# Two attentions and two routed FFNs: block rows turned two blocks ahead, stores ahead of loads in the residual stages, 16 gather places, and a mask added by TensorE

**Trace summary.** How to read it: one execution, slowest core, us unless ns; L and a number is a source line. 1 busy time by engine, 2 the same in 40 slices (tenths; PEclk the granted TensorE clock), 3 DMA queues, 4 the chain that set the end, 5 groups by cost and what they waited for, 6 DMA issues and landing times.

```text
span 2757.2 us, 44858 instructions; the slowest of 8 cores (2741.8 to 2757.2 us)
## 1 busy us (share of the span) xinstructions
PE 2324.4 (84%) x13492; PEld 1000.2 (36%) x13492; DVE 1467.0 (53%) x2676; ACT 1175.4 (43%) x1448; POOL 637.2 (23%) x757
## 2 busy tenths in 40 slices
PE   5799999998777998888887987777679988888896
PEld 2322222222233444444433432222334444444442
DVE  4666666666465552223228845677756622323277
ACT  2188889889712113444421115555221134444300
POOL 2100000000021013444436520000130034444355
PEclk9999999999999999999998999997789999999998
DMA  6432323222267246656457741000374176645477
GB/s 149 100 54 46 48 47 53 49 39 45 56 201 151 39 121 215 188 161 181 154 157 204 201 125 16 16 9 1 105 214 80 31 214 203 207 148 168 144 241 251
DMA packets 120898, 332.91 MB, mean 121 GB/s; under 512 B 31200, under 2 KB 31456, under 8 KB 115808
## 3 DMA queue, kind: packets, MB, share of 16 engines
q0 software_dynamic: 71568, 202.51, 31.8%
q1 hardware_dynamic: 49104, 127.54, 13.9%
HBM read 505.07 MB, written 109.05 MB: 223 GB/s over the span
## 4 chain that ended last, share of the span: by engine, by line
PE 55%; ACT 12%; DVE 11%; DMA 10%; issue 10%; DVEq 0%; ACTq 0%; POOL 0%; SPq 0%; POOLq 0%
PE PP L783 10%; PE PP L744 10%; PE PP L515 7%; ACT XGT L837 5%; PE PP L572 5%; PE PP L551 5%; PE PP L818 5%; DMA x<-xt 5%; PE PP L421 4%; PE PP L391 4%; ACT E L614 3%; DVE rcp L713 2%; DVE xt L444 2%; DMA G<-yd,slot_i 2%; ACT Y L861 2%
## 5 line engine op out<-in xcount | busy, mean ns | idle before, releaser
L614 ACT ACTIVATE E<-PP,bias 128x1024 bf16<-128x1024 f32 (+1 forms) x608 | 644.5, 1110 | 181.7 <-PE PP L551 171.1
L744 PE MATMUL PP<-XT,SGU 128*128 128x512 bf16 x2048 | 481.0, 384 | 9.4 <-DVE HH L1074 5.0
L783 PE MATMUL PP<-SL,XGT 128*128 128x512 bf16 x1280 | 306.1, 382 | 117.8 <-ACT XGT L837 111.9
L515 PE MATMUL PP<-XT,wqk 128*128 128x512 bf16 x1024 | 309.9, 402 | 41.2 <-DVE nmax L670 19.1
L572 PE MATMUL PP<-E,ones 128*64 128x512 bf16 (+1 forms) x1216 | 254.2, 412 | 78.4 <-ACT num L629 38.1
L1082 DVE TENSOR_TENSOR hb<-sil,PP 128x256 bf16<-128x256 bf16 x160 | 67.4, 421 | 464.9 <-ACT sil L843 464.9
L744 PEld LDWEIGHTS PP<-XT,SGU 128*128 128x128 bf16 x2048 | 194.3, 99 | 219.3 <-issue 25.6
L551 PE MATMUL PP<-Q,K 64*128 64x512 bf16 (+2 forms) x1376 | 244.4, 371 | 12.4 <-ACT E L614 9.0
L1148 POOL DMA_INDIRECT SL<-wbf,wrow_i x160 | 160.5, 1003 | 400.0 <-PE PP L773 361.4
L391 PE MATMUL PP<-SDW,HH 128*128 128x512 bf16 x1024 | 229.4, 385 | 9.1 <-DVE xt L438 5.3
L713 DVE RECIPROCAL rcp<-den 128x128 f32<-128x128 f32 x256 | 226.1, 922 | 12.3 <-ACT num L629 6.5
(11 more groups left out here) (162 smaller groups left out, 2729.2 us busy)
## 6 DMA issues: line engine op xcount, KB each, us to landing
yd<-Y SPq DMA_DIRECT2D x160, 256.0 KB, 2.1
wbf<-wexp POOLq DMA_DIRECT2D x48, 512.0 KB, 5.6
x<-xt SPq DMA_DIRECT2D x48, 512.0 KB, 5.3
xt<-x SPq DMA_DIRECT2D x48, 512.0 KB, 4.7
xt<-xin SPq DMA_DIRECT2D x32, 512.0 KB, 4.6
SGU<-sgu POOLq DMA_DIRECT2D x32, 512.0 KB, 6.0
xnd<-xn SPq DMA_DIRECT2D x32, 256.0 KB, 3.9
SDW<-sd POOLq DMA_DIRECT2D x32, 256.0 KB, 16.8
```

Of the source, the lines that this page charges most:

```text
L515: mm = e.matmul(P[bank], wqk[p % 2][:, w0:w0 + 128], XT[:, cc * S + qc * QC:cc * S + qc * QC + QC], start=(cc == 0), stop=(cc == CC - 1))
L614: e.activation(E[n % 4][:].rearrange("p (h q) -> p h q", h=2)[:, :, lo:QC], PP[n % 2][:].rearrange("p (h q) -> p h q", h=2)[:, :, lo:QC], ...
L744: mm = e.matmul(P[b + m // 8], SGU[hc % 2][:, m * 128:m * 128 + 128], XT[:, cc * S + qc * QC:cc * S + qc * QC + QC], start=(cc == 0), stop ...
L783: mm = e.matmul(P[4 + i % 2], XGT[i % 2][:, cc * 128:cc * 128 + 128], SL[i % 4][:, cc * 512:cc * 512 + 512], start=(cc == 0), stop=(cc == 7))
```

**Starting point.**

| what | before |
|---|---|
| time, median of 3 runs | 2755.82 us |
| profiled execution, its own time | 2759.12 us |
| its span, slowest core | 2757.2 us (cores 2741.8 to 2757.2) |
| PE busy (TensorE matmul) | 2324.4 us, 84% |
| DVE busy (VectorE) | 1467.0 us, 53% |
| ACT busy (ScalarE) | 1175.4 us, 43% |
| POOL busy (GpSimd) | 637.2 us, 23% |
| DMA, mean over the span | 121 GB/s |
| mean granted TensorE clock | 0.957 of full speed |

**Reference program.**

```python
x = x + attn_a(layernorm(x))   # rope; softmax over all keys, then coefficients above the diagonal set to 0
x = x + ffn(layernorm(x))      # shared expert (2048 wide) + 4 of 16 experts (256 wide) for each token
x = x + attn_b(layernorm(x))   # softmax(scores + mask), mask: key j seen from i only if i - 256 <= j <= i
x = x + ffn(layernorm(x))      # the same weights as the first FFN
```

**Change tried.** In attention b the mask is no longer multiplied into the exponentials by VectorE but added to the scores by TensorE, as a product of the identity with a table of 0 and -30000, over the column ranges in `CUT`. The chain for the bias has four links instead of five, placed in the middle of projection units, each link in the PSUM bank that the unit at work does not use. In the FFN the rows of block i+2 are turned after the shared work of block i, instead of those of block i+1 before it. The first three expert weight loads are issued before the wait for the token lists, the shared down weights in pairs between the loads of the shared gate and up weights, and the routing weights are computed before the block tables. In the residual stages the store of tile t is issued before the load of tile t+2. The sums of the second FFN gather into 16 places instead of 5. Some scratch tiles get new addresses to allow this.

```diff
--- before
+++ after
@@ -78,7 +78,7 @@
-            mb[:, j * QC + lo:j * QC + hi] = ((off >= 0) & (off <= WINDOW)).astype(BF)
+            mb[:, j * QC + lo:j * QC + hi] = np.where((off >= 0) & (off <= WINDOW), 0.0, -30000.0).astype(BF)
@@ -98,6 +98,9 @@
+CUT = (((0, 256), (384, 512)), ((128, 384),), ((0, 128), (256, 512)))
+
+
@@ -126,11 +129,14 @@
-            yield "mm", (p, u, 0, 8)
+            yield "mm", (p, u, 0, 4)
+            if p and u < 4:
+                yield "chain", (p - 1, u)
+            yield "mm", (p, u, 4, 8)
-        if p == 0:
-            for i in range(5):
+        if ahead == 1:
+            for i in range(4):
@@ -158,18 +164,19 @@
-        if p + 1 < CC and n < total:
-            if a and k >= 54 and k % 2 == 0:
-                yield "chain", (p + 1, (k - 54) // 2)
-            if not a and k < 5:
-                yield "chain", (p + 1, k)
-        if not a and p + ahead < CC and n < total:
-            lo, hi = 64 * k // 12, 64 * (k + 1) // 12
-            for m in range(lo, hi):
-                yield "mm", (p + ahead, m // 8, m % 8, m % 8 + 1)
-                if m % 8 == 7:
-                    for i in range(3):
-                        yield "rope", (p + ahead, m // 8, i)
+        if a and p + 1 < CC and n < total and k >= 54 and k % 2 == 0 and k < 62:
+            yield "chain", (p + 1, (k - 54) // 2)
+        if not a and n < total:
+            if p + ahead < CC:
+                for m in range(64 * k // 12, 64 * (k + 1) // 12):
+                    if m % 8 == 4 and m < 32:
+                        yield "chain", (p + 1, m // 8)
+                    yield "mm", (p + ahead, m // 8, m % 8, m % 8 + 1)
+                    if m % 8 == 7:
+                        for i in range(3):
+                            yield "rope", (p + ahead, m // 8, i)
+            elif p + 1 < CC and k % 2 == 0 and k < 8:
+                yield "chain", (p + 1, k // 2)
@@ -260,13 +267,14 @@
+    G16 = [at(f"G16_{i}", (128, H), BF16, 32 + 2 * i) for i in range(16)]
@@ -317,6 +326,13 @@
+    def row_slot(q):
+
+        if q < 64:
+            return G[q % 5], ts[f"g{q % 5}"], 16 * (q // 5 + 1)
+        k = (q - 64) % 16
+        return G16[k], ts[f"g{k}"], 16 * ((q - 64) // 16 + 1 + len([m for m in range(64) if m % 5 == k]))
+
@@ -330,32 +346,36 @@
             e.wait_ge(fs["bd"], (ph // 2) * 80)
             e.wait_ge(fs["ys0"], (ph // 2) * 640)
             e.wait_ge(fs["ys1"], (ph // 2) * 640)
-        for t in range(NT + 2):
+
+        def load(t):
             n = 16 * ph + t
-            if t < NT:
-                k = n % 3
-                if n >= 3:
-                    if n - 3 >= 16:
-                        e.wait_ge(ts[f"xs{k}"], 16 * stored(n - 3))
-                    if n - 3 < 64:
-                        e.wait_ge(ts["xns"], n - 2)
-                if ph >= 2:
-                    e.wait_ge(ts[f"xs{(n - 16) % 3}"], 16 * stored(n - 16))
-                src = xres[ph - 1] if ph else xres[0]
-                e.dma_start(out=xt[k][:], in_=src[t * 128:(t + 1) * 128, :]).then_inc(ts[f"xl{k}"], 16)
-            if t >= 2:
-                m = n - 2
+            k = n % 3
+            if n >= 3:
+                if n - 3 >= 16:
+                    e.wait_ge(ts[f"xs{k}"], 16 * stored(n - 3))
+                if n - 3 < 64:
+                    e.wait_ge(ts["xns"], n - 2)
+            if ph >= 2:
+                e.wait_ge(ts[f"xs{(n - 16) % 3}"], 16 * stored(n - 16))
+            src = xres[ph - 1] if ph else xres[0]
+            e.dma_start(out=xt[k][:], in_=src[t * 128:(t + 1) * 128, :]).then_inc(ts[f"xl{k}"], 16)
+
+        load(0)
+        load(1)
+        for t in range(NT + 1):
+            n = 16 * ph + t
+            if ph and t < NT:
                 if ph in (1, 3):
-                    e.wait_ge(ts["ad"], m - 15)
-                if ph in (2, 4):
-                    e.wait_ge(ts["cm"], 64 * (ph // 2 - 1) + 4 * (t - 2) + 4)
-                if ph:
-                    e.dma_start(out=xres[ph][(t - 2) * 128:(t - 1) * 128, :],
-                                in_=xt[m % 3][:]).then_inc(ts[f"xs{m % 3}"], 16)
-                if ph in (1, 3):
-                    e.wait_ge(ts["xns"], m + 1)
-                    e.dma_start(out=xnd[ph // 2][(t - 2) * 128:(t - 1) * 128, :],
-                                in_=xn[m % 2][:]).then_inc(ts[f"xd{m % 2}"], 16)
+                    e.wait_ge(ts["ad"], n - 15)
+                else:
+                    e.wait_ge(ts["cm"], 64 * (ph // 2 - 1) + 4 * t + 4)
+                e.dma_start(out=xres[ph][t * 128:(t + 1) * 128, :], in_=xt[n % 3][:]).then_inc(ts[f"xs{n % 3}"], 16)
+            if ph in (1, 3) and t:
+                e.wait_ge(ts["xns"], n)
+                e.dma_start(out=xnd[ph // 2][(t - 1) * 128:t * 128, :],
+                            in_=xn[(n - 1) % 2][:]).then_inc(ts[f"xd{(n - 1) % 2}"], 16)
+            if t + 2 < NT:
+                load(t + 2)
 
     def tensor_tiles(e, ph):
         if ph == 0:
...
@@ -440,8 +460,9 @@
-                        e.wait_ge(ts[f"g{q % 5}"], 16 * (q // 5 + 1))
-                        e.scalar_tensor_tensor(x, G[q % 5][:], w4[:, 4 * t + k:4 * t + k + 1], x,
+                        rows, sem, count = row_slot(q)
+                        e.wait_ge(sem, count)
+                        e.scalar_tensor_tensor(x, rows[:], w4[:, 4 * t + k:4 * t + k + 1], x,
@@ -518,26 +539,25 @@
-                if i == 0:
+                bank = 6 + (i + (not a)) % 2
+                if i < 2:
-                    for z in range(2):
-                        fill(6 + z, s["cr"], 2 * p + z + 1)
-                        for j in range(4):
-                            mm = e.matmul(P[6 + z][32 * j:32 * j + 32, :], sel32,
-                                          sq[:, z * S + j * QC:z * S + j * QC + QC],
-                                          start=True, stop=True, tile_position=(0, 32 * j))
-                        mm.then_inc(s["cn"], 1)
+                    fill(bank, s["cr"], 2 * p + i + 1)
+                    for j in range(4):
+                        mm = e.matmul(P[bank][32 * j:32 * j + 32, :], sel32, sq[:, i * S + j * QC:i * S + j * QC + QC],
+                                      start=True, stop=True, tile_position=(0, 32 * j))
+                    mm.then_inc(s["cn"], 1)
-                    fill(6, s["cx"], p + 1)
-                    e.transpose(P[6][0:2, 0:128], nmax[:], identf).then_inc(s["ct"], 1)
-                elif i == 4:
+                    fill(bank, s["cx"], p + 1)
+                    e.transpose(P[bank][0:2, 0:128], nmax[:], identf).then_inc(s["ct"], 1)
+                else:
-                    fill(7, s["bia"], p + 1)
-                    e.matmul(P[7][:, 0:1], neg16[:], nred[:], start=True, stop=True).then_inc(s["cbm"], 1)
+                    fill(bank, s["bia"], p + 1)
+                    e.matmul(P[bank][:, 0:1], neg16[:], nred[:], start=True, stop=True).then_inc(s["cbm"], 1)
@@ -550,7 +570,15 @@
-                                      start=(lo == segs[0][1]), stop=(hi == QC))
+                                      start=(lo == segs[0][1]), stop=(a and hi == QC))
+                if not a:
+                    if n == 0:
+                        e.wait_ge(s["cs"], 16)
+                    cuts = [(max(lo, segs[0][1]), hi) for lo, hi in CUT[kind] if hi > segs[0][1]]
+                    for lo, hi in cuts:
+                        for h in range(2):
+                            mm = e.matmul(P[b + h][:, lo:hi], identb, maskb[:, kind * QC + lo:kind * QC + hi],
+                                          start=False, stop=(hi == cuts[-1][1]))
@@ -563,7 +591,7 @@
-                if kind != "full" and kind != "ones":
+                if kind == "diag":
@@ -795,11 +820,12 @@
         e.wait_ge(s["mu"], o["mu"] + LEAD)
         e.wait_ge(s["tok"], o["tok"] + 3)
         turn(0)
+        turn(1)
         gate_up(0)
         for i in range(NBLK):
-            if i + 1 < NBLK:
-                turn(i + 1)
             unit(LEAD + i // 4, 4 * (i % 4), 4 * (i % 4) + 4)
+            if i + 2 < NBLK:
+                turn(i + 2)
             e.wait_ge(s["hm"], o["hm"] + i + 1)
             if i:
                 e.wait_ge(s["he"], o["he"] + i)
@@ -847,10 +873,11 @@
         for U in range(LEAD):
             silu(U)
         turned(0)
+        turned(1)
         gate(0)
         for i in range(NBLK):
-            if i + 1 < NBLK:
-                turned(i + 1)
+            if i + 2 < NBLK:
+                turned(i + 2)
             if i % 4 == 2:
                 silu(LEAD + i // 4)
             if i + 1 < NBLK:
...
@@ -1126,11 +1152,23 @@
         o = {n: f * v for n, v in TOTAL.items()}
         ph = 2 * f + 1
         e.wait_ge(ts["pr"], 16 * ph)
-        for hc in range(16):
-            e.dma_start(out=SD[:, hc * H:hc * H + H], in_=ap["sd"][hc]).then_inc(s["sdl"], 16)
+
+        def block_weights(i):
+            b = (i % NSEQ) * SEQ + i // NSEQ
```

(79 more changed lines are left out.)

**Estimate beforehand.** The prediction took in-order TensorE to set the pace in the routed blocks. Savings of 60 + 28 + 22 + 10 + 6 = 126 us gave 2630 us, range 2570 to 2695; faster 0.93, within 0.2% 0.03, slower 0.04.

**Outcome.** Run time went down by 4.0%.

The change took the kernel from 2756.99 us to 2649.44 us (medians of four runs each); the ratio of its runs to those of before is 0.9599, 95% interval 0.9569 to 0.963.

What follows compares the result with a forecast made beforehand.

Steps and rivals of the forecast that it cites:

- The sum of the forecast, 126 us: Whole kernel: 60 blocks, 28 residual stages, 22 second attention, 10 earlier weights, 6 gather places; 126 us saved.
- Attention b, forecast 22 us: Second attention: spreading the maxima chain and freeing VectorE of the mask saves net 22 us.
- 50 us of waits less 28 us for the mask: Second attention: about 50 of TensorE's 34 and 38 us waits go; the mask's 61,440 columns cost TensorE 28 us.
- Routed blocks, forecast 60 us net: Both FFNs' routed blocks: turning two blocks ahead saves 110 us; late gathers give some back; net 60 us saved.
- 55 forecast: Routed blocks: no more gate/up wait for ScalarE's copy, 0.7 us in each of 79 blocks; 110 us over two FFNs.
- 1 to 3 us for each of some 15 loads of a new expert: Routed blocks: some 15 new-expert weight loads per FFN delay gathers and give back 1 to 3 us each.
- a turn needs its rows a block sooner, and behind a new expert's weights a gather is late: Routed blocks: rows needed about 7 us after issue; a gather behind a new expert's weights has taken 13.06 us.
- Residual stages, forecast 28 us: Two residual stages before the FFNs: stores issued first let two overlap; 28 us saved for both.
- 4.8 us per tile: Residual stages before the FFNs: loads, TensorE and traffic then hold a tile near 4.8 us, against 5.7 per store before.
- Earlier weights, forecast 10 us: First FFN: earlier expert weights and shared weights save about 10 us.
- Last stage, forecast -6 us: End of the kernel: 16 gather places for VectorE's sums save about 6 us.
- VectorE runs nearly without gaps, so more gather places give a little: End of the kernel: VectorE's sums run nearly without gaps, so 16 gather places give only about 6 us.

**Why the prediction was right, and where it was off.**

The forecast was 2630 us (2570 to 2695), faster; measured were 2649.44 us against 2756.99 before. The main cause of the outcome is attention b, 58.4 of the 128.7 us that a median core gained; the routed blocks gave 46.9 and the two residual stages ahead of the FFNs 26.9 us. The sum of the forecast, 126 us, was met by a median core, but by terms of other sizes than forecast. That they add up so nearly is luck: attention b brought 36 us more, while the blocks brought 13, the earlier weights 8 and the last stage 15 us less.

Attention b, forecast 22 us, measured 58.4. The mechanism was named: TensorE waited for the chain that finds the maxima and, behind VectorE's long queue, for ScalarE's copies of each group's sums. With the mask alone put back on VectorE the stage took 300.5 us, with the chain alone put back 310.8 us, with both changes 275.0 us, before 333.4 us; the chain's spread is worth 33 to 36 us, the mask's move 23 to 26 us. The mis-sized step is the balance "50 us of waits less 28 us for the mask". The 28 were right: with VectorE masking in both kernels, adding TensorE's mask made TensorE busy for 28.8 us more on core 0. The waits were sized too low: on core 0 TensorE's idle time in the stage fell from 88 to 23 us, by 66. And a term was missing: all other matmuls became shorter, by some 21 us (244.7 busy us before, against 252.3 less 28.8), as the mean granted clock of the stage rose from 0.84 to 0.97; a matmul of the projections took 416 ns in the mean before and 381 with the change. 66 less 29 plus 21 makes the 58. The busy time goes with the clock: where the mask alone was put back TensorE ran the same matmuls as before, for 241.0 us at a mean clock of 0.87 on core 1 and for 226.1 us at 0.92 on core 3, against 244.7 us at 0.84 before.

In the middle of the stage the granted clock was 0.90 on core 0 before, a mean of the 1.2 and 2.4 GHz levels, with TensorE idle for a quarter of the time; it was 1.00 with the change, and 0.95 with the chain put back. The Trainium skill, page "TensorE: Matmul & The Clock Gate", section "Part 1: The HAM clock gate", says that the low level is the default and that activity lifts it; this trace agrees, with 181 busy us of 240 at 0.90 and 34 of 35 at 1.00. The busy share alone does not tell the clock, though: with the mask put back alone core 0 stood at 1.00 with TensorE busy for 157 of 202 us, core 1 at 0.92 with 162 of 202. A kernel that masks on both engines (296.6 us) parts what the mask's move brought: 21.6 us of its 25.5 come from VectorE's queue, the rest goes with the mask's matmuls, with which the clock stood at 0.98 to 1.00 on all cores instead of 0.92 to 1.00.

Routed blocks, forecast 60 us net, measured 46.9. The gain was sized well: a block fell from 4.86 to 4.12 us between stalls, 0.74 x 79 = 58 us per FFN against 55 forecast. What was given back was sized too low: 58 less 21.7 and 25.2 leaves 33 to 36 us per FFN, where 25 a side had been set aside (55 less 30 net). The forecast took 1 to 3 us for each of some 15 loads of a new expert; 33 to 36 us are 2.2 to 2.4 for each, in the upper half of that. The step "a turn needs its rows a block sooner, and behind a new expert's weights a gather is late" is shown: gathering the rows of a block ahead of the weights of the block before, in the same queue and with nothing else altered, shortened the blocks to 347.0 and 347.7 us, so that 27 and 20 of those us came back, and the kernel to 2586.95 us. The one late gather that the forecast names, of 13.06 us, stood behind a 512 KB load of shared weights as well, issued 0.9 us before it. The Trainium skill, page "DMA: Bandwidth & Descriptors", section "Queues, rings and completion order", says of the queues that SyncE and ScalarE issue to that descriptors are consumed in ring order on each DMA engine. Gathers and expert weights go by GpSimd's queue here, and the trace shows the like for it: the waits for rows on core 4 fell from 26.4 and 30.3 us to 4.1 and 1.0 by the order of issue alone.

Residual stages, forecast 28 us, measured 26.9. With the old order of loads and stores alone put back the stages took 100.3 and 98.2 us instead of 86.2 and 86.3, nearly the 101.2 and 98.2 of before the change: one store waited for the one ahead, and with stores first two overlap (core 4 issues one at 769.07 and the next at 772.88 us, and a store takes 5.2 us to land). The forecast gave no row for its 4.8 us per tile, but the 15 us that the first of the stages gained over its 16 tiles are the step from 5.7 to 4.8.

Earlier weights, forecast 10 us without a row for it, measured 2.3 in the shared units of the first FFN. TensorE's waits for shared and expert weights in that FFN, 1.2 to 9.6 us by core and 3.7 in the median, are gone on all cores; part of them lies in the blocks' figure, and no run puts the early loads back alone.

Last stage, forecast -6 us, measured +9.3: the one term of the wrong sign. "VectorE runs nearly without gaps, so more gather places give a little" looked only at VectorE's waits for gathers. It overlooked that 16 gathers issued at once hold up others: on the four cores of one die TensorE got one or a few matmuls at a time, with gaps of up to 2.3 us, for 8 to 17 us, and with 5 places again the stretch was gone (136.9 us for the stage, and 2625 to 2649 us for the kernel). It also overlooked that a load now stands behind a store that waits for VectorE, a few us. Through what the gathers hold TensorE up, and why on one die only, stays open. The Trainium skill, page "Runtime: NRT & Kernel Launch", section "Instruction fetch mechanics", says that a sequencer fetches its instructions through a DMA queue of its own. That this queue was starved is not shown: the DMA view of core 4 lists no packet of an instruction queue between 2511 and 2528.5 us, inside the stretch.

The slowest core, finally, sets the time. With the change the cores' spans lie 41.3 us apart instead of 15.4 us, so 128.7 us on a median core became 107.6 us of the kernel. The forecast had no term for that. The slowest core (4) took 15.6 us more than the median in the blocks of the second FFN, 7.4 in the residual stage ahead of attention b and 6.5 in the last stage. But neither late gathers nor the stretch alone makes the spread: with the gathers put ahead of the weights the spans lay 42.0 us apart, with 5 gather places again 59.2 us. Its cause stays open.

**What to carry to other kernels.**

When an engine that works in order waits often and briefly, spreading the waits into work that does not need the same buffers can bring more than the waits themselves, since the granted clock can rise with it: add that term. Here the spread of the chain alone took 23 us off TensorE's idle time on a median core and 33 us off the stage. When a pipeline is made one step deeper, look at what each queue sends ahead of the data that is now needed sooner; here the order of two issues was worth 62 us, more than half of what the whole change brought. More places for prefetching are not free: a burst of transfers can hold up an engine that is not waiting for them, and on eight cores the worst one counts.

**What was not expected of the hardware.**

With up to sixteen row gathers in flight there came a stretch of 8 to 17 us in which TensorE, waiting for no semaphore that the profile shows, ran one or a few matmuls at a time; the chain of waits of core 4 puts 17.02 us of it down to "another core or an unknown queue". It went by dies: in each of six profiled kernels with 16 places all four cores of one die had it and none of the other, and in the two with five places no core did.

VectorE's mask, 60.6 us of busy time over attention b, cost 21.6 us of the stage. TensorE's mask added 28.8 us to TensorE's busy time, but while VectorE also masked it lengthened the stage by less than 2 us where the clock was full without it, and shortened it by 11 us on the two cores whose clock stood at 0.92.
